# Eight stages of a layer stack put into one block, with data waits in place of barriers

**Trace summary.** How to read it: one execution, slowest core, us unless ns; L and a number is a source line. 1 busy time by engine, 2 the same in 40 slices (tenths; PEclk the granted TensorE clock), 3 DMA queues, 4 the chain that set the end, 5 groups by cost and what they waited for, 6 DMA issues and landing times. The chain is left out here.

```text
span 1923.1 us, 35959 instructions
## 1 busy us (share of the span) xinstructions
PE 1702.3 (89%) x10911; PEld 1365.3 (71%) x10912; DVE 1355.2 (70%) x2857; ACT 1002.8 (52%) x2208; POOL 664.6 (35%) x640
## 2 busy tenths in 40 slices
PE   3877999599999899979999997987799999988986
PEld 1224888477777788857777796765688888887764
DVE  7997666878885566678777748554888888657643
ACT  4654443477874344357777633111687887633111
POOL 1663222266662022236656503000455555212000
PEclk8997999799999899989999997999899999988988
DMA  0000110100000011010000003696211000021984
GB/s 29 0 1 27 45 48 28 53 20 19 19 8 1 23 50 49 27 55 23 25 19 14 1 1 120 202 252 178 75 31 30 25 30 11 1 84 55 262 239 134
DMA packets 39478, 111.15 MB, mean 58 GB/s; under 512 B 5504, under 2 KB 23664, under 8 KB 32240
## 3 DMA queue, kind: packets, MB, share of 16 engines
q1 hardware_dynamic: 39408, 110.26, 19.8%
HBM read 109.19 MB, written 1.05 MB: 57 GB/s over the span
## 5 line engine op out<-in xcount | busy, mean ns | idle before, releaser
L1320 POOL TENSOR_TENSOR xn<-xn 128x512 f32<-128x512 f32 x138 | 180.2, 1306 | 272.0 <-DVE xn L1215 272.0
L1306 POOL TENSOR_SCALAR prob<-prob,recip 128x256 f32<-128x256 f32 (+2 forms) x256 | 229.8, 912 | 71.6 <-DVE recip L1199 71.5
L1110 ACT ACTIVATE prob<-banks,peak 128x256 f32<-128x256 f32 (+3 forms) x384 | 190.4, 501 | 104.1 <-DVE peak L1190 97.9
L959 PE MATMUL banks<-pt,v 128*128 128x256 f32 (+3 forms) x768 | 204.4, 409 | 6.9 <-ACT pt L1045 6.9
L959 PEld LDWEIGHTS banks<-pt,v 128*128 128x128 f32 x768 | 145.2, 190 | 73.9 <-issue 31.9
L914 PE MATMUL banks<-k_hi,q_hi 128*128 128x256 f32 (+2 forms) x384 | 154.2, 401 | 25.1 <-DVE k_lo L1206 24.8
L1190 DVE TENSOR_REDUCE peak<-banks 128x1 f32<-128x256 f32 (+3 forms) x384 | 161.6, 448 | 20.5 <-PE banks L918 17.6
L594 POOL TENSOR_TENSOR gu_lo<-gu,gu_hi 128x512 fp32r<-128x512 f32 x36 | 46.8, 1301 | 294.6 <-ACT gu_hi L552 294.6
L935 PE MATMUL banks<-ident,prob 128*128 128x128 f32 x864 | 142.5, 282 | 3.2 <-DVE pt L1043 3.2
L563 ACT ACTIVATE silu<-gate 128x512 f32<-128x512 f32 x72 | 43.1, 599 | 159.1 <-PE up L515 159.0
L1215 DVE TENSOR_TENSOR xn<-xn,ropes 128x512 f32<-128x512 f32 x138 | 124.3, 901 | 0.0
(11 more groups left out here) (249 smaller groups left out, 5193.3 us busy)
## 6 DMA issues: line engine op xcount, KB each, us to landing
wgu<-in_w_gu SPq DMA_DIRECT2D x32, 1408.0 KB, 14.8
wd<-in_w_d SPq DMA_DIRECT2D x32, 704.0 KB
gu<-in_w SPq DMA_DIRECT2D x36, 256.0 KB, 2.7
wd<-in_w SPq DMA_DIRECT2D x36, 128.0 KB, 2.0
wkv<-in_mha_kv SPq DMA_DIRECT2D x16, 256.0 KB, 2.6
wq<-in_mqa_q SPq DMA_DIRECT2D x16, 128.0 KB, 2.0
wo<-in_mqa_o SPq DMA_DIRECT2D x16, 128.0 KB, 2.2
wq<-in_gqa_q SPq DMA_DIRECT2D x16, 128.0 KB, 2.1
```

Source lines behind the costliest of these rows:

```text
L959: last = pe.matmul(o_bank[:, x * P:to], v[:, s, x, at:at + P], pt[:, s, x, first:first + to - x * P], start=(j == 0), stop=(j == NQ - 1))
L1110: last = act.activation(prob[:, s, cols[t]:cols[t] + n], s_bank[gi][:, psum_col[t]:psum_col[t] + n], ACT.Exp, bias=peak[:, s, t:t + 1], ac ...
L1306: last = pool.tensor_scalar(part, part, recip[:, s, t:t + 1], None, ALU.mult)
L1320: pool.tensor_tensor(cosed[:, r % 2, :], cosed[:, r % 2, :], swap[:, r % 2, :], ALU.add) \
```

**Old kernel.**

| | us |
|---|---|
| median of 3 runs (lowest to highest) | 1926.79 (1923.84 to 1929.45) |
| the profiled execution | 1924.93 |
| its span | 1923.1 |
| PE busy in it | 1702.3 (89%) |
| DVE busy | 1355.2 (70%) |
| ACT busy | 1002.8 (52%) |
| POOL busy | 664.6 (35%) |

**Computes.**

```python
x = x + selective_scan(norm(x), ...)     # 16 states per channel, B, C and delta from projections of norm(x)
x = x + ffn0(norm(x), ...)               # 16 experts + shared, all experts on all tokens, top 8 weighted
x = x + attn_mqa(norm(x), ...)           # 16 heads of 128, one k/v head, causal, own second norm with gamma
x = x + ffn0(norm(x), ...)
x = x + attn_gqa(norm(x), ...)           # 16 heads, 4 k/v heads, causal
x = x + ffn1(norm(x), ...)               # 64 experts, top 6, 32 places per expert and block, + shared
x = x + attn_mha(norm(x), ...)           # 16 k/v heads, window of 128
x = x + ffn1(norm(x), ...)
```

**Change tried.** All eight stages go into one block. Buffers get fixed places: SBUF behind the kept tensors is cut into four zones at 0, 64, 96 and 142 KB, and each stage takes its buffers from a zone by hand; PSUM is one tensor `banks`. The barriers and the branches between stages go. In their place:

- DVE's statistics of a pair of tiles wait for the add of that pair (`Norm(after=...)`).
- SP waits for a count of the stage before (`free`, in the capacity mixture also `opened`) before its first loads: in `mixture` for the scan's `ready` or the attention's last `okept` (all heads' outputs copied to `o`), in `capacity_mixture` for the last `okept` before the small loads and the shared weights and for the last `o_used` (the output projection's last matmul) before the expert weights. Attention's loads wait for nothing of the stage before but the clearing below.
- A stage's semaphores are cleared one stage later: POOL, after its own list of the following stage, waits until all five engines have joined that stage (`retire`), clears, and counts `cleared`; every engine waits for `cleared` before it begins the stage after that one (`run`). The freed numbers are used again by the stage two further on.
- The last stage stores `x` in four DMAs, each after the add of its pair of tiles.

The core of the diff, indentation left out of account:

```diff
+class Stage:
+    def __init__(self, nc, g, nr, older):
+        self.nc, self.g, self.nr, self.counts, self.bodies = nc, g, nr, [], {}
+        for c in older.counts if older else ():
+            nc.release_semaphore(c.sem)
...
+    def run(self, eng, body):
+        if self.nr >= 2:
+            eng.wait_ge(self.g.cleared.sem, self.nr - 1)
+        if body not in ("sync", "vector"):
+            self.joined(eng)
+        self.bodies[body](eng)
+    def joined(self, eng):
+        if self.nr:
+            eng.sem_inc(self.g.left[(self.nr - 1) % 2].sem, 1)
+    def retire(self, pool):
+        pool.wait_ge(self.g.left[self.nr % 2].sem, 5 * (self.nr // 2 + 1))
+        nums = sorted(c.sem.num for c in self.counts)
+        first = nums[0]
+        for a, b in zip(nums, nums[1:] + [None]):
+            if b != a + 1:
+                pool.sem_clear(range(first, a + 1))
+                first = b
+        pool.sem_inc(self.g.cleared.sem, 1)
...
-def finish(nc, counts):
-    nc.clear_and_free_semaphores([c.sem for c in counts])
-    nc.all_engine_barrier(sem_only=True)
...
                 for t in range(h * half, (h + 1) * half):
+                    if r == 0 and t % 2 == 0 and self.after:
+                        count, first = self.after
+                        wait(dve, count, first + t // 2 + 1)
                     dve.bn_stats(g.bn[:, t, :], src[:, t, :]).then_inc(self.stats.sem, 1)
...
-def mixture(nc, g, d):
+def mixture(st, g, d, free, after):
...
-        @block.sync
+    @st.sync
         def _(sp):
+        wait(sp, *free)
+        st.joined(sp)
             sp.dma_start(router[:, :, :], d["router0"]).then_inc(c["loaded"].sem, 16)
...
-def capacity_mixture(nc, g, d):
+def capacity_mixture(st, g, d, free, after, opened, out=None):
...
         def _(sp):
+        wait(sp, *free)
             for to, name in ((router[:, :, :], "router1"), (ranks1[:, :], "before"), (slot1[:, :], "slot1"),
                              (own[:, :], "own")):
                 sp.dma_start(to, d[name]).then_inc(c["loaded"].sem, 16)
             sp.dma_start(shgu[:, :, :, :], d["shared1_gu"].rearrange("p a c n -> p a c n")).then_inc(c["shared_w"].sem, 16)
             sp.dma_start(shd[:, :, :], d["shared1_d"]).then_inc(c["shared_w"].sem, 16)
+        wait(sp, *opened)
+        st.joined(sp)
             with sp.Fori(0, NG1 // BODY) as i:
...
+        if out is not None:
+            for t in range(0, NT, 2):
+                sp.wait_ge(c["added"].sem, t // 2 + 1)
+                sp.dma_start(out[:, t:t + 2, :], g.x[:, t:t + 2, :]).then_inc(c["stored"].sem, 16)
+            sp.wait_ge(c["stored"].sem, 16 * NT // 2)
...
+        mix_a = Stage(nc, g, 1, None)
+        mixture(mix_a, g, ins, free=(scan.c["ready"], NC), after=(scan.c["left"], 0))
+        mqa = Stage(nc, g, 2, scan)
+        attention(mqa, g, ins, (mix_a.c["added"], 4 * NU0 - 4), "mqa", kv_every=HEADS, window=False, gamma=g.gamma, again=True)
...
+        cap_a = Stage(nc, g, 5, mix_b)
+        capacity_mixture(cap_a, g, ins, free=(gqa.c["okept"], HEADS * NSEQ), opened=(gqa.c["o_used"], 2 * NT),
+                         after=(gqa.c["left"], 0))
...
             def _(sp):
                 sp.dma_start(g.x[:, :, :], ins["x"]).then_inc(loaded.sem, 16)
                 sp.dma_start(g.ident[:, :], ins["ident"]).then_inc(loaded.sem, 16)
                 sp.dma_start(g.gamma[:, :], ins["gamma"]).then_inc(loaded.sem, 16)
-                sp.wait_ge(loaded.sem, 48)
+            scan.run(sp, "sync")
+            mix_a.run(sp, "sync")
...
+        @block.gpsimd
+        def _(pool):
+            scan.run(pool, "gpsimd")
+            mix_a.run(pool, "gpsimd")
+            scan.retire(pool)
+            mqa.run(pool, "gpsimd")
+            mix_a.retire(pool)
...
```

More of the change, by code:

```diff
@@ L438, in selective_scan @@
-    finish(nc, [*c.values(), *norm.counts])
-def mixture(nc, g, d):
-    c = {n: Count(nc, n, p) for n, p in (
+    _, _, early, _ = st.areas()
+    late = Area(st.nc, g.zones[0][0], g.zones[1][1])
+    xw = late.take("xw", [P, NC, XROWS], F32)
+    dtw = late.take("dtw", [XROWS, H], F32)
+    vecs = late.take("vecs", [P, 2 * NC + NC * N_STATE], F32)
+    pick1 = late.take("pick1", [A3, HALF], F32)
+    pick = late.take("pick", [A3, HALF, P], BF16)
+    rows = late.take("rows", [XROWS, T], F32)
@@ L685, in mixture @@
-    finish(nc, [*c.values(), *norm.counts])
-def attention(nc, g, d, name, kv_every, window, gamma=None, again=False):
+    _, _, z3, z4 = st.areas()
+    router = z3.take("router", [P, NC, NE0], F32)
+    gu = z3.take("gu", [P, 2, GU], F32)
+    gu_hi = z3.take("gu_hi", [P, 2, GU], F32R)
+    gu_lo = z3.take("gu_lo", [P, 2, GU], F32R)
+    wd = z3.take("wd", [P, 2, H], F32)
+    wd_hi = z3.take("wd_hi", [P, 2, H], F32R)
+    wd_lo = z3.take("wd_lo", [P, 2, H], F32R)
+    silu = z3.take("silu", [P, NSEQ, SEQ], F32)
@@ L695, in attention @@
+def attention(st, g, d, after, name, kv_every, window, gamma=None, again=False):
     UNITS = HEADS * NSEQ
@@ new lines, in out_half @@
+        def out_half(u):
+            t, half = u // 2, u % 2
+            wait(pe, c["wo_low"], HEADS)
+            wait(pe, c["o_low"], u + 1)
+            to = banks[:, t // 2, (t % 2) * H:(t % 2 + 1) * H]
+            for h in range(WO):
+                o_hi, o_lo = (part[:, half, h, :] for part in o_stage)
+                hi, lo = (w[:, half * WO + h, :] for w in (wo_hi, wo_lo))
+                pe.matmul(to, o_hi, hi, start=(half == h == 0), stop=False)
+                pe.matmul(to, o_hi, lo, start=False, stop=False)
+                last = pe.matmul(to, o_lo, hi, start=False, stop=(half == 1 and h == WO - 1))
+            last.then_inc(c["o_used"].sem, 1)
@@ new lines, in _, with o_half, head_at @@
+        for n in range(-3, 0):
+            slot(0, n)
+        with pe.Fori(0, LOOPS) as i:
+            for n in range(BODY):
+                slot(i, n)
+        for n in range(BODY):
+            slot(LOOPS, n)
+        for u in range(2, 2 * NT):
+            out_half(u)
+    def o_half(u):
+        return o[:, (u % 2) * WO:(u % 2 + 1) * WO, u // 2 * P:(u // 2 + 1) * P]
+    def head_at(i, h):
+        return bass.ds(i * U + h, 1) if not isinstance(i, int) else slice(i * U + h, i * U + h + 1)
@@ L1876, in stages @@
-def stages(nc, g, ins):
-    selective_scan(nc, g, ins)
-    mixture(nc, g, ins)
-    attention(nc, g, ins, "mqa", kv_every=HEADS, window=False, gamma=g.gamma, again=True)
-    mixture(nc, g, ins)
-    attention(nc, g, ins, "gqa", kv_every=4, window=False)
-    capacity_mixture(nc, g, ins)
-    attention(nc, g, ins, "mha", kv_every=1, window=True)
-    capacity_mixture(nc, g, ins)
+    low, high = -(-nc.sbuf_base // 64) * 64, nc.sbuf_usable_end // 32 * 32
+    kept = Area(nc, low, high)
+    g.x = kept.take("x", [P, NT, H], F32)
```

2810 lines of the change are left out of this document (1415 added, 1395 removed).

**Forecast.** Eight successive stages each have their own limit; the change touches only their seams. From the profiled 1924.93 us, 8.6 + 3.0 + 2.3 + 2.1 - 4.8 = 11.2 gives about 1914, range 1909 to 1918 (8 in 10: 1906 to 1922).

**Effect.** The kernel now needs 0.97% less time.

The changed kernel took 1907.9 us (median of 4 runs, 1905.13 to 1912.04) against 1927.11 (4 runs, 1923.84 to 1929.45): a ratio of 0.9903 with a 95% interval of 0.988 to 0.9927, so 19.2 faster. Its profiled execution took 1905.13 with a span of 1903.3.

The account below looks back on a forecast made before the run.

Parts of the forecast that it names:

- Seams, 8.6: Between stages: removing seven barrier waits ahead of DVE's statistics gains 8.6 us, bounds 7.8 and 8.6.
- Start, 3.0: Scan's start: `pick` issued without a barrier lets POOL, then PE, begin earlier; 3.0 us gained, if POOL does not stop statistics.
- Capacity starts, 2.3: Both capacity starts: POOL's shared-weight work moves a stage earlier, router sooner; 2.3 us together, bounds 0 and 3.
- End, 2.1: Kernel's end: last of four smaller stores lands sooner after the adds; 2.1 us gained, bounds 0.95 and 2.9.
- Projections, -4.8: Two output projections: POOL's moved work blocks DVE's subtractions and stalls PE; 2.4 us lost each, 4.8 in all.
- upper case (POOL first): Output projection: POOL's subtract starts before DVE's, DVE waits to 1122.4, and PE waits 3.1 us.
- rival 1: Projections' stall also lowers PE's clock afterwards: 5.5 us lost in each, 1920 in all; chance 0.17.
- Expert loops, 0 +- 5.1: Expert loops: same work in the same order gains nothing; chance can add 5.1 us on either side.
- a sign of being wrong: Expert loops: the two together changing by more than 5 us would show the prediction wrong.
- Rival 2: Output projections: no stall at all, so gains of 16.0 us remain and time is 1909; chance 0.13.
- Rival 4: Seams: something else ends the wait as late as the barrier, 8.6 us not gained, 1922; chance 0.10.
- rival 3: Output projections: POOL starves DVE, 11 us lost in each with lower clock, 1931; decides from 10.9 each; chance 0.04.

Follow-up runs that it names:

- the longer one: Changed kernel and the one before, both unaltered, timed again: 1914.97 (12 runs) against 1926.48 (29 runs), ratio 0.9976.
- the one without the loops' scatter: Changed kernel against the one before, both loading only a quarter of the down weights in the expert loops: 1879.67 against 1896.98 us.
- putting 8.9 in: Two extra DVE statistics ahead of each of seven norms, added to the changed kernel with a quarter of the down weights: 1889.35 against 1879.67 us.
- cut traces: Profiled executions of the kernel before and the changed one, both with a quarter of the down weights loaded in the expert loops: spans 1896.5 and 1880.4.
- the second pair: Second profiled executions of the changed kernel and the one before, both unaltered: spans of 1914.8 and 1934.3 us.
- gated: Changed kernel with POOL's work on the shared weights in eight pieces, each behind one DVE subtraction of the projection: 1907.66 us (12 runs).
- cut kernels: Kernels loading a quarter of the down weights in the expert loops, 6 runs each: before 1896.98, changed 1879.67 us.
- POOL in pieces: Changed kernel with a quarter of the down weights, POOL's shared-weight work in eight pieces between DVE's subtractions: 1875.23 against 1879.67 us.
- lean: Changed kernel with a quarter of the down weights loaded in the expert loops, output not the layer's: 1878 in its one execution.

**Why the prediction was right, and where its sizes were off.**

The forecast of 1914 stood 10.9 below the profiled execution before; the first comparison gave 19.2, the longer one 11.5, the one without the loops' scatter 17.3. Direction and mechanisms held; by the last, the sum was too small by about 6, and single terms were off on both sides. That the longer comparison ended within 1 us of 1914 is luck, since the loops' scatter is in it. The 0.3% (5.8 us) from which the prediction would tell a change is too little for this kernel, whose 12 and 29 runs spread over 22 and 40 us.

- *Seams, 8.6*: right. All seven gaps are 0.0, and putting 8.9 in cost 9.7. Clearing semaphores a stage later held DVE up at no seam.
- *Start, 3.0*: right. PE's first transposes came at 10.83, 0.03 past the 10.4 to 10.8 that I gave. POOL did not stop the statistics (1.40 and 1.37 beside its cast, as without it). This bears out the rule of the Trainium skill that the prediction cited ("SBUF — State Buffer", "Who interferes with whom"), that a DVE instruction with one SBUF input outside the two-port modes does not contend. At DVE's cast the gain is 3.4 and 2.8 between traces in which PE's matmuls run at like pace, and 3.0 in the two cut traces (25.71 and 22.67, both slow). The pace itself, fast or slow, moves this place by 2 to 3 in either kernel, from execution to execution, and the sum had no term for it.
- *Capacity starts, 2.3*: 3.8 in the first pair of traces. The router came at 9.19 and 9.18, as forecast, and the last start gained 1.5, near the 1.6 of the working. The first gained 2.3 and not 0.7: there the same 32 matmuls also took 5.33 and not 6.24, and PE came to its upper level sooner in the products behind them. This does not repeat: over all traces without POOL beside them these 32 matmuls take 4.6 to 7.1, and in the second pair PE reaches the matmuls of the places 1.2 sooner at the first start and 0.2 later at the last. The earlier router alone is worth 0.7 and 1.1 in the first pair, 0.7 and 0.8 in the second.
- *End, 2.1*: 1.9.
- *Projections, -4.8*: -7.8. The mechanism was the one described, one subtraction of 4.37 and 4.33 in each; but PE waited 2.9 and 2.8, near the upper case (POOL first) and not the mean of both, and in gqa 1.9 more came by the lower clock, as rival 1 had it; in the second trace 1.6 came that way in gqa and 1.7 in mha. So rival 1 had a part of the mechanism, which the sum left out, though not its 5.5 each. That is the term of the sum that was mis-sized; gated shows that the loss in the projection was avoidable, not that the whole kernel gains it.
- *Expert loops, 0 +- 5.1*: too narrow. From the third load of wgu to the last add the same work took 130 to 146 in eight loops of four traces. I had two loops of one trace and took their difference as the bound. In the first pair the two loops together changed by 8.3, more than the 5 that I had named as a sign of being wrong; the cut kernels show that it was scatter for the greater part. Without slips a loop is 122.6 in the changed kernel, and 125.4 and 123.2 in the one before, whose pairs take 9.7 to 10.0 + 5.9 and not 9.6 + 5.9; 1.5 of the 125.4 lies behind the last load, at a granted clock of 0.94. (With POOL in pieces the loops are 124.1 and 124.2, of which the same stretch makes 1.4.) Why the same list of work runs 0.1 to 0.4 faster in a pair is not shown; the buffers lie at other addresses, and that was not tried.
- *What had no term.* In the mixtures and attentions of the cut kernels, 1.6 in favour of the change is left after seams and projections, with single stages between -2.5 and +2.3; the granted clock in them differs, and no run separates its cause.

The two cut traces (spans 1896.5 and 1880.4) close the account: seams 8.6, start and scan 3.1, capacity starts to the third load of wgu 4.9, end 2.1, projections -7.7, loops 3.4, rest 1.6, in all 16.0 of 16.1. So the five terms of my sum give 11.0 net in these traces (7.4 in the first pair), near the forecast by errors that cancel, and the 5.0 on top lie in stretches that I had put at nothing. Of the 4.9 at the capacity starts only 2.4 is gained by the matmuls of the places; the rest comes behind them, at places that the change did not touch. The cut also moved something there: in the kernel before, with the cut's additional loads, POOL starts 8.9 behind the statistics of the first start and not 7.0, and the router comes at 9.19 already. The cause of these 2.5, of the loops' 3.4 and of the rest stays open.

Rival 2's number (1909) lay nearest to the first result, but for a wrong reason: the stall was there. Rival 4 is refuted by the seams, and rival 3 by the 4.8 and 3.0, well under 10.9.

**What to carry to other kernels.**

Where stages are bound by a serial start, a barrier is worth about its visible gap (8.6 here, and 8.9 put back cost 9.7); read it in the waits and sum. Before a load is moved ahead, look for the POOL work that comes with it: it goes where the load goes, and beside DVE operations with two inputs in SBUF it should be cut to what fits between two of them. Then measure the whole: a stall that is gone in one stage need not be a gain at the end. And before a few per mille are believed, find the part of the kernel that scatters, and take that out (here a quarter of the bytes that the loops load) from both sides of the comparison. Compare traces stage by stage, and more than one of each kernel: the start's 0.9 was two executions at unlike pace.

**What the runs showed of the hardware.**

The same idle stretch of PE lowered the clock in one program and not in another. The first score matmul of mqa comes after a wait of 3.21 in the changed kernel and in lean, 36 and 35.6 us into the stage; PE's row and the window around it, of the changed kernel and then of lean:

```profile
376.48 0.38 PE L963 MATMUL banks<-k_hi,q_hi 128*128 128x256 f32 x1 [3.21 <-DVE k_lo L1256]
```

```profile
374.43:382.43 8.00, 5.95 (x35) 4.62 (x36) 6.61 (x17) 6.91 (x18) 7.29 (x7) 1.00 0.07 18
```

```profile
375.52 0.38 PE L963 MATMUL banks<-k_hi,q_hi 128*128 128x256 f32 x1 [3.21 <-DVE k_lo L1256]
```

```profile
373.89:381.89 8.00, 6.37 (x32) 5.13 (x33) 5.75 (x14) 5.63 (x15) 6.62 (x7) 0.79 0.06 18
```

Both programs have the same lists up to the capacity stage. Each repeats its own clock in its second execution (1.00 and 0.79), and mqa takes 303.9 in the one and 306.7 in the other. The cut alone does not decide it: with the cut and POOL in pieces it is 303.8, at 1.00. So a stage in which nothing was changed can move by 3 us from program to program, and repeat that exactly: two executions that agree do not show that the change did it.

At the very start PE's matmuls ran at half pace (1036 against 592 ns) from 15.7 to about 20 us in the first trace of the changed kernel, and at full pace there in its second. The granted clock in the windows reads 1.00 in both: ahead of its first fall the record of these executions does not tell the level.
